# A sharded hybrid attention block: the front of the kernel reordered across ScalarE, VectorE, GpSimd and TensorE

## The edit

ScalarE runs deviations and normalisations before the copies of turned chunks, and all four tiles of the last chunk go to GpSimd, whose two large memsets move ahead of its normalisation. The Exp table is loaded earlier. The query's sum and differences move from VectorE to GpSimd, in between the key steps. The middle part of key chunk 2 comes after the last chunk's middle part. On TensorE `values(2)` and `values(3)` come earlier, and the gathers contract over all 128 rows, with the selection matrix zero in the added 96. Two warm-up matmuls go.

```diff
-WARM_MAX = {5: 1, 6: 1, 7: 2, 8: 2, 9: 2, 10: 2, 11: 2}
+WARM_MAX = {7: 2, 8: 2, 9: 2, 10: 2, 11: 2}
...
-        stack_sel = sb("stack_sel", [STRIP, N_SEL], BF16)
+        stack_sel = sb("stack_sel", [P, N_SEL], BF16)
...
+            pool.memset(nmax_p[:].rearrange("p a q m -> p (a q m)").bitcast(F32), 0.0).then_inc(filled, 1)
+            pool.memset(qst[:, PE_STACKED:, :].rearrange("p h t -> p (h t)").bitcast(F32), 0.0).then_inc(filled, 1)
             for c in range(CHUNKS):
...
-                for n in range(c * TPC, c * TPC + TPC // 2):
+                for n in range(c * TPC, c * TPC + (TPC // 2 if c < CHUNKS - 1 else TPC)):
...
-            pool.memset(nmax_p[:].rearrange("p a q m -> p (a q m)").bitcast(F32), 0.0).then_inc(filled, 1)
-            pool.memset(qst[:, PE_STACKED:, :].rearrange("p h t -> p (h t)").bitcast(F32), 0.0).then_inc(filled, 1)
...
-            for c in range(CHUNKS - 1):
-                k_rest_part(c)
-                k_low_part(c)
+            def q_sum():
+                pool.wait_ge(q_half, 1)
+                pool.tensor_tensor(work[:, 2, 0:OWN], work[:, 2, 0:OWN], work[:, 2, OWN:], ALU.add).then_inc(q_roped, 1)
+            def q_rest_part():
+                pool.wait_ge(q_high, 1)
+                pool.tensor_tensor(work[:, 3, 0:OWN], work[:, 2, 0:OWN], q_parts[:, 0, :], ALU.subtract).then_inc(q_rest, 1)
+            def q_low_part():
+                pool.wait_ge(q_mid, 1)
+                pool.tensor_tensor(q_parts[:, 2, :], work[:, 3, 0:OWN], q_parts[:, 1, :], ALU.subtract).then_inc(q_low, 1)
+            k_rest_part(0)
+            q_sum()
+            k_low_part(0)
+            q_rest_part()
+            k_rest_part(1)
+            q_low_part()
+            k_low_part(1)
+            k_rest_part(2)
+            k_low_part(2)
...
             copy_turned(0)
             normalise(1)
             deviation(2)
-            copy_turned(1)
             normalise(2)
             deviation(3)
+            copy_turned(1)
+            preload(1, ACT.Exp)
             copy_turned(2)
             act.wait_ge(cols_loaded, 16)
             k_high_part(0)
-            normalise(3)
-            preload(1, ACT.Exp)
-            q_high_part()
             copy_turned(3)
             k_mid_part(0)
+            q_high_part()
+            k_high_part(1)
             q_mid_part()
-            k_high_part(1)
             copy_v(0)
             k_mid_part(1)
             k_high_part(2)
             fill_q()
-            k_mid_part(2)
...
             last_high_part()
             fill_k(0, 0)
             last_mid_part()
+            k_mid_part(2)
             copy_v(1)
+            copy_v(2)
             fill_k(0, 1)
             fill_k(1, 0)
-            copy_v(2)
+            copy_v(3)
             fill_k(1, 1)
-            copy_v(3)
...
-            rope_k(1, split_q)
-            rope_k(2, split_q_low)
+            rope_k(1)
+            rope_k(2)
...
-                pe.wait_ge(xn_ready[c], 2)
+                pe.wait_ge(xn_ready[c], 2 if c < CHUNKS - 1 else 1)
...
-                                         q_parts[0:STRIP, part, :], start=(part == 0), stop=(part == 2))
+                                         q_parts[:, part, :], start=(part == 0), stop=(part == 2))
...
-                                         stack_sel[:, at:at + SPAN], k_parts[0:STRIP, part, half, n, :],
+                                         stack_sel[:, at:at + SPAN], k_parts[:, part, half, n, :],
...
                     max_scores(o[1])
                     if o[1] == 1:
+                        values(2)
                         gather_k(0, 1)
                         gather_k(1, 0)
                     if o[1] == 3:
-                        values(2)
+                        values(3)
                         gather_k(1, 1)
-                    if o[1] == 4:
-                        values(3)
```

More of the change, by code:

```diff
@@ L828, in scales, with rope_k @@
                                          op0=ALU.mult, op1=ALU.mult).then_inc(shift_ready, 1)
-            def rope_k(c, between=None):
+            def rope_k(c):
                 dve.wait_ge(k_ready, c + 1)
@@ L839, in rope_k @@
                                          op0=ALU.add, op1=ALU.mult).then_inc(rope_half, 1)
-                if between:
-                    between()
                 dve.wait_ge(rope_half, 2 * (c + 1))
@@ L851, in rope_q @@
                                          op0=ALU.add, op1=ALU.mult).then_inc(q_half, 1)
[L852 to L862, removed]
             last_cs = slice((CHUNKS - 1) * CHUNK, CHUNKS * CHUNK)
@@ L1595, in stack_selection @@
     one = np.uint16(0x3F80)
-    sel = np.zeros((STRIP, N_SEL), np.uint16)
+    sel = np.zeros((P, N_SEL), np.uint16)
     for h in range(PE_STACKED):
```

## The program it belongs to

```python
x = x + attn_a(layernorm(x))      # 16 heads of 8, 2048 keys, rotary q and k, softmax, projection
x = x + ffn(layernorm(x))         # token-shift mix, sigmoid gate, squared relu
x = x + attn_b(layernorm(x))      # attention between the 16 heads of one token
x = x + ffn(layernorm(x))         # the same ffn again

# attn_a
q, k, v = heads(x @ Wq + bq), heads(x @ Wk + bk), heads(x @ Wv + bv)
q, k = rope(q), rope(k)
attn = softmax(einsum('bhic,bhjc->bhij', q, k) / sqrt(8))
out = einsum('bhij,bhjc->bhic', attn, v) @ Wp + bp
```

## Baseline

| | before |
|---|---|
| time, median of 3 runs | 181.71 us (181.35 to 181.79) |
| profiled execution, its own time | 181.21 us |
| its span, slowest core | 179.4 us |
| spans of the 8 cores | 177.7 to 179.4 us |
| TensorE matmul busy | 158.6 us (88%) |
| VectorE busy | 129.9 us (72%) |
| ScalarE busy | 117.3 us (65%) |
| GpSimd busy | 57.4 us (32%) |

### One profiled run, no edit

How to read it: one execution, slowest core, us unless ns; L and a number is a source line. 1 busy time by engine, 2 the same in 40 slices (tenths; PEclk the granted TensorE clock), 3 DMA queues, 4 the chain that set the end, 5 groups by cost and what they waited for, 6 DMA issues and landing times.

```text
span 179.4 us, 3630 instructions; the slowest of 8 cores (177.7 to 179.4 us)
## 1 busy us (share of the span) xinstructions
PE 158.6 (88%) x1335; PEld 73.2 (41%) x1335; DVE 129.9 (72%) x231; ACT 117.3 (65%) x248; POOL 57.4 (32%) x131
## 2 busy tenths in 40 slices
PE   7975975998999999999999999998888898987982
PEld 2342652552333333434333333332333654566641
DVE  6668986726997979797998979986005275999632
ACT  3265955345799989898898998989856545122150
POOL 7137464840431345327554462201000002110000
PEclk9999995559999999999999999999999978999999
DMA  4994015553434355022211220000000000000000
GB/s 109 263 311 161 8 44 135 84 57 53 62 55 68 67 126 133 7 22 26 22 14 12 22 27 0 0 5 0 4 0 0 4 0 0 0 0 0 4 0 29
DMA packets 5556, 8.67 MB, mean 48 GB/s; under 512 B 1966, under 2 KB 3136, under 8 KB 5536
## 3 DMA queue, kind: packets, MB, share of 16 engines
q1 hardware_dynamic: 3540, 6.87, 14.9%
q0 software_dynamic: 1568, 1.38, 6.9%
q10 hardware_dynamic: 432, 0.20, 0.7%
HBM read 5.37 MB, written 0.33 MB: 32 GB/s over the span
## 4 chain that ended last, share of the span: by engine, by line
PE 58%; DVE 15%; ACT 15%; issue 4%; DMA 4%; POOL 3%; SPq 0%; DVEq 0%; POOLq 0%; ACTq 0%
PE psum L1367 16%; PE psum L1314 10%; PE psum L1350 10%; ACT probs L702 5%; DMA x<-in_x 4%; PE psum L1442 2%; PE psum L1216 2%; PE psum L1188 2%; ACT L563 2%; PE psum L1332 2%; PE psum L1376 2%; DVE probs L1052 1%; DVE probs L1068 1%; POOL k_parts L453 1%; DVE probs L1071 1%
## 5 line engine op out<-in xcount | busy, mean ns | idle before, releaser
L930 DVE TENSOR_REDUCE mpart<-psum 128x1 f32<-128x1024 f32 x64 | 75.9, 1218 | 11.0 <-PE psum L1314 10.6
L702 ACT ACTIVATE probs<-psum 128x512 f32<-128x512 f32 x128 | 69.6, 597 | 9.3 <-PE psum L1350 6.9
L1367 PE MATMUL psum<-probs,v 128*32 128x256 f32 x512 | 40.0, 390 | 0.0
L1314 PE MATMUL psum<-kst,qst 50*128 50x512 bf16 x128 | 25.8, 405 | 1.3 <-ACT kst L606 1.3
L1350 PE MATMUL psum<-qmx,kst 50*128 50x256 bf16 x256 | 25.0, 270 | 1.5 <-ACT probs L702 0.5
L371 POOL DMA_DIRECT2D kst<-k_parts x42 | 24.3, 588 | 2.9 <-DVE k_parts L874 2.7
L485 POOL CAST nmax_p<-nmax 128x4 bf16<-128x4 f32 x16 | 3.2, 201 | 51.6 <-DVE nmax L937 51.6
L1314 PEld LDWEIGHTS psum<-kst,qst 50*128 50x128 bf16 x128 | 6.2, 93 | 27.7 <-issue 25.1
L1367 PEld LDWEIGHTS psum<-probs,v 128*32 128x32 f32 x512 | 10.8, 108 | 12.4 <-issue 10.7
L1350 PEld LDWEIGHTS psum<-qmx,kst 50*128 50x128 bf16 x256 | 9.6, 93 | 12.1 <-ACT probs L702 5.8
L1147 PE MATMUL psum<-acc_sb 128*128 128x512 bf16 x31 | 10.9, 484 | 1.2 <-DVE acc_sb L877 1.2
(11 more groups left out here) (206 smaller groups left out, 210.8 us busy)
## 6 DMA issues: line engine op xcount, KB each, us to landing
probs<-in_trig SPq DMA_DIRECT2D x4, 512.0 KB, 10.2
x<-in_x SPq DMA_DIRECT2D x4, 256.0 KB, 6.6
w_late<-in_w_late SPq DMA_DIRECT2D x1, 832.0 KB, 5.3
kst<-k_parts SPq DMA_DIRECT2D x14, 48.0 KB
kst<-k_parts POOLq DMA_DIRECT2D x14, 48.0 KB, 2.7
kst<-k_parts SPq DMA_DIRECT2D x14, 32.0 KB
kst<-k_parts POOLq DMA_DIRECT2D x14, 32.0 KB, 2.7
qst<-q_scratch SPq DMA_DIRECT2D x2, 168.0 KB
```

The source lines that it names most:

```text
L702: act.activation(probs[:, (h // 2) % 2, h % 2, KT_ITEM * g:KT_ITEM * (g + 1), :].rearrange("p t n -> p (t n)"), bank(n % SLOTS), ACT.Exp, ...
L930: dve.tensor_reduce(mpart[:, h % 2, r % QT, r // QT:r // QT + 1], max_banks(i), AX_X, ALU.max).then_inc(max_taken, 1)
L1314: last = pe.matmul(max_banks(i)[:, half * CHUNK:(half + 1) * CHUNK], qst[a:b, h, qt * P:(qt + 1) * P], kst[a:b, h, n * CHUNK:(n + 1) * CHU ...
L1367: last = pe.matmul(acc_strips(pair)[STRIP * s:STRIP * (s + 1), :], v32[:, t, 2 * pair + e, :], probs[:, pair % 2, e, t, :], start=(it == 0 ...
```

## Timing with the edit

Faster: a run takes 4.8% less time than it did.

| | before | after |
|---|---|---|
| time, median of 4 runs | 181.56 us (181.35 to 181.79) | 172.63 us (171.87 to 174.04) |
| profiled execution, its own time | 181.21 us | 172.00 us |
| its span, slowest core | 179.4 us | 170.2 us |
| spans of the 8 cores, median | 178.4 us | 169.5 us |
| TensorE matmul busy | 158.6 us | 152.6 us |

The ratio is 0.9521, with a 95% interval of 0.9472 to 0.9570: 8.9 us faster. A later comparison of the same two kernels on another chip gave 172.91 us and a ratio of 0.9486 (0.9407 to 0.9564).

The account below looks back on a forecast made before the run. A chain of small dependent steps bounds 16 to 41 us, then TensorE from about 60 us. Sum: 181.7 - 5.7 (splits, value and warm-up matmuls) - 2 (clock) + 1 (waits) = 175.0 us, range 172.0 to 179.6.

Parts of the forecast that it names:

- The splits would end 2.5 to 3.3 us earlier: Front: the last bf16 split ends 2.5 to 3.3 us earlier; gathers that began at 30.09 us begin near 27.
- Both named parts: Front: ScalarE's normalisation (0.87 us) and Exp load (1.28 us) leave the chain; VectorE's query steps (1.41, 1.21 us) go to GpSimd.
- The estimate of 0.6 us for a query step on GpSimd: GpSimd in the front: three query steps of some 0.6 us, taken as half of a 1.15 us key step.
- VectorE's long query steps would leave it: VectorE in the front: query steps of 1.41 and 1.21 us go to GpSimd, so keys 1 to 3 rotate earlier.
- Eight value matmuls off the path and two warm-up matmuls less, 2.75 us: TensorE: value matmuls (2.00 us) move into the wait before the gathers; two warm-up matmuls (0.75 us together) go.
- The clock, 0 to 4 us, counted as 2: TensorE, clock 0.50 from 27 to 40-41 us: kept or regained sooner, 0 to 4 us gained, 2 counted.
- denser work ahead: TensorE before the low-clock stretch: denser work may keep the clock or return it sooner, 0 to 4 us.
- All gathers ran at half clock: TensorE in the kernel before: all gathers ran at granted clock 0.50, 2.77 us for twelve.
- One microsecond lost to half-met waits and slower landing of the stacked keys: A cost set against the gains: half-met waits and later landing of stacked keys, 1 us.
- The way to a slower kernel: Front: serial GpSimd ends the last split no earlier, clock falls some 6 us sooner; near 183 us. Chance of slower: 0.07.

Follow-up runs that it names:

- the repeated profile: The changed kernel run again, unedited, as yardstick for the runs that undo one part: 172.91 us (172.1 to 173.56).

## Looking back

### Why the prediction was right, and where its sizes were off

The main cause of the 8.9 us: TensorE no longer falls to half clock (1.2 GHz, granted 0.50) for 13.7 us of the front, mainly because its gathers, the matmuls that stack the key and query parts, contract over 128 rows and not 32. With the gathers alone put back on 32 rows the changed kernel took 177.36 us, 4.4 to 4.7 us more; that single item is the largest. The second cause is that the splits of keys and query into bf16 parts end earlier, so that the twelve gathers behind them start 3.0 us earlier.

- **The splits would end 2.5 to 3.3 us earlier: right.** The gathers behind them start 3.0 us earlier in the median of the cores. Both named parts carry it. With ScalarE's old order alone put back they start 2.4 us later (174.6 us), with the query's three steps back on VectorE 2.1 us later (173.71 us). The two add up to more than 3.0: one late engine is enough to hold up the chain, so most of the gain needs both. The estimate of 0.6 us for a query step on GpSimd was near: 0.73, 0.67 and 0.67 us.
- **VectorE's long query steps would leave it: right, and the runs showed why they were long.** The query sum took 1.41 us beside a GpSimd step that had begun 0.03 us earlier and ended at 18.44 us; the sum ended 0.28 us behind it. With the query's steps put back on VectorE the sum took 0.42 us, as GpSimd was idle. By the Trainium skill, page "SBUF — State Buffer", section "Who interferes with whom", a VectorE instruction with two SBUF inputs contends with a GpSimd instruction that reads SBUF, and the port pair that they share is an exclusive lock. The traces agree.
- **Eight value matmuls off the path and two warm-up matmuls less, 2.75 us: too much.** The durations had been read at half clock. There the stretch from the twelve gathers to the end of VectorE's seventh max reduction shrank from 14.3 us to 12.5 us, about 1.8 us. The 12.5 us are those of the changed order with its gathers on 32 rows, on the three cores that had lost the clock for 13.7 us. At full clock the values' move is worth 0.7 us, measured with the values alone put back: they take 1.16 us there, and 0.65 us of wait for GpSimd hides part of it.
- **The clock, 0 to 4 us, counted as 2: the term that was mis-sized most.** It was worth 3.7 us in that stretch. The reason given, denser work ahead, was not the one that mattered most. The same dense order over 32 rows lost the clock on seven of eight cores. The old loose order over 128 rows lost it for 3.4 to 6.8 us instead of 13.7, and the spans of the cores that never stood at 0.81 came out 4.7 us shorter. With both, all eight cores kept it in one profile and seven of eight in the other. The prediction's reading of the diff passed over the widened gathers, so that this term came near its upper end by luck: with the dense order alone the gain was 4.2 us (177.36 against 181.56 us). Why the added rows hold the clock is open; whether the query's or the keys' gathers matter more was not tried either.
- **"All gathers ran at half clock": misread.** In the kernel before the query's six gathers and the first six of the keys' 24 ran at full clock, in 0.82 us from 23.48 us and 0.83 us from 25.08 us. The clock fell at 26.7 us on that core. The other 18 ran at half clock, so nothing in the sum hung on it.
- **One microsecond lost to half-met waits and slower landing of the stacked keys: did not come.** From the seventh max on, the two kernels need 134.3 and 134.2 us. No wait for keys stacked by DMA appears among TensorE's waits of the changed kernel.
- **The way to a slower kernel, GpSimd doing query and key steps in turn and the clock falling sooner: did not come**, though part of it is visible. The last split to finish is now GpSimd's low part of key chunk 2, at 26.37 us, 1.0 us behind VectorE's last one. GpSimd waited 2.0 us for ScalarE's middle part of that chunk, which now comes after the last chunk's; whether the old place would be better was not tried.

The sum was therefore 3.0 + 1.8 + 3.7 and a few tenths that no run assigns, against 5.7 + 2 - 1: 8.9 us against 6.7. The Trainium skill, page "TensorE: Matmul & The Clock Gate", part 1 ("The HAM clock gate"), says that the array's clock has an idle level of 1.2 GHz and a busy one of 2.4 GHz. The traces agree on the two levels, 0.50 and 1.00. In this case equal durations did not keep the clock equally: at full clock six gathers take 0.83 us over 32 rows and 0.84 us over 128.

### What to carry to other kernels

When a stretch of a profile shows a granted clock of 0.50, price it first: TensorE work on the chain there can shrink by up to about half, as the twelve gathers did from 2.77 to 1.49 us. Matmuls with few contraction rows could here be widened over zero weights (the added rows held other heads' keys) at no cost in their own time. Look at the granted clock of every core, as one execution can hold cores of both kinds and so prices the clock by itself. Undoing the parts of a change one at a time on a chain handed between engines gives losses that overlap, so do not add them.

### What the runs showed of the hardware

- Six gathers took 0.83 us over 32 rows and 0.84 us over 128 at full clock, but the clock was lost on seven of eight cores in the profile with the first, and on none and one of eight in two profiles with the second.
- The fall and the return of the clock differ by core in one execution of one program: in the changed kernel with 32-row gathers core 0 was low for 3.4 us, core 7 for 13.7, core 3 not at all, and spans ran from 169.4 to 174.2 us.
- Gathers over 128 rows are not enough alone: the clock fell for 3.4 to 6.8 us on four of four undisturbed cores of the kernel before with them, on four of eight cores of the changed kernel with its values late, and on three of eight with the query's steps on VectorE.
- A later fall of 3.4 us, between 136 and 150 us, came on cores 0, 6 and 7 of the kernel before and on cores 1 and 4 of the changed one. Those cores took 134.95 to 135.25 us from the seventh max to the end, the others 134.1 to 134.3 us. The slowest core of either profile was one of them.
- In the changed kernel single cores still fall: in the repeated profile core 6 was at 0.50 for 3.4 us, with a span of 170.9 us against a median of 169.55. That such falls spread its times over 171.87 to 174.04 us is likely, but was not isolated.
- On one chip pairs of cores ran at a granted clock of 0.81, from about 22 us on in the profile of the kernel before with widened gathers. The Trainium skill, page "TensorE: Matmul & The Clock Gate", part 1, tells of a peak-current limit at 13/16 that takes a whole die of four cores. The level agrees (0.81). The grouping does not, where cores 0 to 3 are one die and 4 to 7 the other: cores 2, 3, 4 and 5 had it and cores 0, 1, 6 and 7 did not.
